# Wide cross-attention: unsplit fp32 weights weighing the values in two column halves, row sums on GpSimd, and one query product for each head pair

## Reference, cut to the stage that changes

The kernel is a whole two-layer decoder. The change is in the cross-attention of the second layer: 16 heads of 64, one key and value head shared by all.

## Time and profile before

| quantity | value |
|---|---|
| time, median of 3 runs | 235.59 us (235.41 to 246.57) |
| profiled execution: its time / span of its slowest core | 234.65 us / 232.9 us |
| granted TensorE clock, 138.5 to 200 us | 1.00 |
| busy in 154.2 to 161 us, about one head pair: TensorE, VectorE, ScalarE, GpSimd | 6.55, 6.28, 3.91, 1.90 us |
| two maxima on VectorE (L1721 x2) in the chain of waits | 1.30 us |
| ScalarE: exponential of 128x512, copy of 128x512, of 128x256 | 684, 594, 384 ns |
| VectorE: low part of queries 64x512; of 64x256 | 694; 428 ns |
| VectorE: reciprocal of 128x4 (L1732) | 184 ns |
| TensorE: two fp32 query products of 256 columns (L738 x4, each product is two entries) | 0.88 us |
| TensorE: a float16 product of 512 columns, from start to start | 0.22 us |
| TensorE: row of maxima (L757 x4); output projection (L798 x4) | 0.38; 0.53 us |
| GpSimd: fp32 product of two 128x512 tiles elsewhere in the kernel (L1255) | 1266 ns |

### The profile page before, as it was taken

One profiled execution on the slowest core, in us unless ns is written; L12 is line 12 of the kernel. 1 busy time (PEld: TensorE's weight loads), 2 busy tenths in 40 slices (PEclk: granted clock), 3 DMA queues, 4 the chain that ended last, 5 costly groups with the idle time before them and its releaser, 6 DMA issues.

```text
span 232.9 us, 5156 instructions; the slowest of 8 cores (229.7 to 232.9 us)
## 1 busy us (share of the span) xinstructions
PE 194.5 (83%) x2128; PEld 139.3 (60%) x2129; DVE 152.2 (65%) x374; ACT 79.3 (34%) x152; POOL 62.2 (27%) x83
## 2 busy tenths in 40 slices
PE   4796888779599777897887767899999999799992
PEld 3484554536336455653646633576767788688892
DVE  7589567294872966755344668889999963462354
ACT  3046671426101521424331136466655541010000
POOL 8973427950161010000001103342123340100001
PEclk9998999999858999999759999999999999889999
DMA  4999991000000000000000000000000000000000
GB/s 101 233 248 336 353 323 43 3 1 3 3 0 0 0 4 0 0 3 0 3 0 3 0 0 3 0 4 3 0 3 0 4 3 3 0 0 3 0 0 23
DMA packets 2039, 9.94 MB, mean 43 GB/s; under 512 B 224, under 2 KB 864, under 8 KB 1760
## 3 DMA queue, kind: packets, MB, share of 16 engines
q1 hardware_dynamic: 2016, 9.61, 14.0%
HBM read 9.48 MB, written 0.13 MB: 41 GB/s over the span
## 4 chain that ended last, share of the span: by engine, by line
PE 53%; DVE 30%; ACT 7%; issue 4%; DMA 3%; POOL 2%; SPq 1%; POOLq 0%; DVEq 0%; ACTq 0%
PE PS L888 6%; DVE NMW L1721 4%; PE PS L473 3%; DVE NMP L1362 3%; DMA R<-in_rows 3%; PE PS L783 3%; PE PS L738 2%; PE PS L401 2%; PE PS L903 2%; PE PS L784 2%; PE PS L554 2%; DVE K L1327 2%; PE PS L447 2%; PE PS L798 2%; PE PS L417 2%
## 5 line engine op out<-in xcount | busy, mean ns | idle before, releaser
L1270 POOL TENSOR_TENSOR AREA<-AREA 128x1024 f16<-128x1024 f32 x8 | 16.8, 2098 | 42.5 <-ACT AREA L1090 42.5
L1090 ACT ACTIVATE AREA<-PS,LN_LIFT 128x512 f32<-128x512 f32 x32 | 20.3, 684 | 15.2 <-PE PS L769 15.2
L1150 POOL TENSOR_TENSOR SM<-SM,powm 128x1 f32<-128x1 f32 (+2 forms) x12 | 7.5, 622 | 66.8 <-DVE SM L1298 66.8
L931 ACT ACTIVATE AREA<-PS,LN_LIFT 128x512 f32<-128x512 f32 (+1 forms) x24 | 15.0, 632 | 24.0 <-PE PS L451 17.9
L401 PE MATMUL PS<-identb 128*128 128x128 bf16 x267 | 20.6, 241 | 2.7 <-POOL identb L1139 2.1
L1721 DVE TENSOR_REDUCE NMW<-PS 128x1 f16<-128x512 f32 x32 | 20.8, 692 | 2.1 <-PE PS L749 1.8
L401 PEld LDWEIGHTS PS<-identb 128*128 128x128 bf16 x267 | 18.9, 110 | 4.8 <-POOL identb L1139 2.1
L1362 DVE TENSOR_REDUCE NMP<-PS 128x4 f16<-128x512 f32 (+2 forms) x24 | 14.2, 626 | 7.4 <-PE PS L418 7.1
L1726 DVE TENSOR_TENSOR AREA<-AREA 128x1024 f16<-128x1024 f32 x8 | 18.9, 2362 | 0.2
L783 PE MATMUL PS<-V,AREA 128*128 128x65 f16 x256 | 17.5, 193 | 0.0
L784 PE MATMUL PS<-V,AREA 128*128 128x64 f16 x256 | 17.5, 194 | 0.0
(11 more groups left out here) (299 smaller groups left out, 416.0 us busy)
## 6 DMA issues: line engine op xcount, KB each, us to landing
W<-in_w SPq DMA_DIRECT2D x1, 3460.0 KB, 30.7
W<-in_w SPq DMA_DIRECT2D x1, 2400.0 KB, 20.9
AREA<-in_convrows SPq DMA_DIRECT2D x1, 768.0 KB, 12.7
AREA<-in_w SPq DMA_DIRECT2D x1, 512.0 KB, 8.6
R<-in_rows SPq DMA_DIRECT2D x1, 512.0 KB, 10.0
W<-in_w SPq DMA_DIRECT2D x1, 416.0 KB, 13.8
W<-in_w SPq DMA_DIRECT2D x1, 259.0 KB, 7.9
W<-in_w SPq DMA_DIRECT2D x1, 256.0 KB, 4.0
```

The lines of the kernel that those rows point to most:

```text
L931: f(PN[:, n % RING, 0:HG * nq], bank(4 + n % 2, 0, HG * nq), func, scale=scale, bias=bias).then_inc(*did("p"))
L1090: f(PX[:, c % 2, kt, :], bank(3 + (NK * c + kt) % 2), ACT.Exp, scale=float(XD) ** -0.5, bias=LN_LIFT[:]).then_inc(*did("px"))
L1270: g_.tensor_tensor(halves(a, 1), a, halves(a, 0), ALU.subtract).then_inc(*did("xlo_pool"))
```

```diff
@@ TensorE
             def wide_q(c):
                 pe.wait_ge(sig["ql"], c)
-                for n in range(2):
-                    h = 2 * c + n
-                    ins = mm(bank(0, n * S, S), weight("xq")[:, h * P:h * P + P], XNT[:], start=True, stop=True)
-                ins.then_inc(sig["xq_ps"], 1)
+                mm(bank(0, 0, S), weight("xq")[:, c * P:c * P + P], XNT[:], start=True, stop=True).then_inc(sig["xq_ps"], 1)
...
-            def wide_weigh(c, head):
-                if head == 0:
-                    pe.wait_ge(sig["xlo"], c + 1)
-                    pe.wait_ge(sig["xlo_pool"], c + 1)
-                    if c:
-                        pe.wait_ge(sig["ox"], c)
-                px = PX[:, c % 2].rearrange("p k n -> p (k n)")
-                for m in (2 * head, 2 * head + 1):
-                    o = bank(5, m * 65, 65)
-                    for kt in range(NK):
-                        for part in (0, 1):
-                            w_ = halves(px, part)[:, kt * 512 + m * P:kt * 512 + m * P + P]
-                            mm(o, w_, V65[:, 0, kt, :], start=kt == 0 and part == 0, stop=False)
-                            ins = mm(o[:, 0:XD], w_, V65[:, 1, kt, 0:XD], start=False, stop=kt == NK - 1 and part == 1)
-                if head:
-                    ins.then_inc(sig["pvx_ps"], 1)
-
-            def wide_out_transpose(c):
-                pe.wait_ge(sig["ox"], c + 1)
-                pe.wait_ge(sig["row"], min(c + 3, NP))
-                for t in range(NT):
-                    ins = tr(bank(6, t * P, P), OX[:, c % 2, t], ident[:])
-                ins.then_inc(sig["oT_ps"], 1)
+            def wide_weigh(c):
+                pe.wait_ge(sig["px"], NK * c + NK)
+                if c:
+                    pe.wait_ge(sig["oT"], c)
+                for kt in range(NK):
+                    for h in range(2):
+                        ins = mm(PS[h * XD:(h + 1) * XD, 5, 0:S], VX[:, kt, :], PX[:, c % 2, kt, h * S:h * S + S],
+                                 start=kt == 0, stop=kt == NK - 1, skip_group_check=True)
+                ins.then_inc(sig["pvx_ps"], 1)
+
+            def wide_sums(c):
+                pe.wait_ge(sig["xsum"], c + 1)
+                for h in range(2):
+                    ins = mm(PS[h * XD:(h + 1) * XD, 5, S:2 * S], ones[:, 0:XD], XS[:, c % 2, h * S:h * S + S], start=True, stop=True)
+                ins.then_inc(sig["den_ps"], 1)
...
-                if 2 <= c:
-                    wide_out_transpose(c - 2)
                 if 1 <= c <= NP:
-                    wide_weigh(c - 1, 0)
+                    wide_weigh(c - 1)
                 if c + 1 < NP:
                     wide_row(c + 1)
                 if 1 <= c <= NP:
-                    wide_weigh(c - 1, 1)
+                    wide_sums(c - 1)
                 if 2 <= c:
                     wide_out(c - 2)
@@ ScalarE
+            def high_halves(c, part, names):
+                for h in range(2):
+                    for to in range(2):
+                        f(QHI[to * XD:(to + 1) * XD, c, h * S + part.start:h * S + part.stop], PS[h * XD:(h + 1) * XD, 0, part], ACT.Copy).then_inc(
+                            *did(names[h] if to else None))
...
             def wide_high(c):
                 act.wait_ge(sig["xq_ps"], c)
-                f(QHI[:, c, :], bank(0), ACT.Copy).then_inc(*did("qh"))
+                high_halves(c, slice(0, S), (None, "qh"))
...
                 if c >= 2 and kt == 0:
                     act.wait_ge(sig["pvx_ps"], c - 1)
+                    act.wait_ge(sig["xsum"], c - 1)
...
-            def wide_oT(c):
-                act.wait_ge(sig["oT_ps"], c + 1)
-                f(OT[:, c, :], bank(6, 0, S), ACT.Copy).then_inc(*did("oT"))
@@ GpSimd
+            def wide_sums(c):
+                if c >= 2:
+                    pool.wait_ge(sig["den_ps"], c - 1)
+                pool.wait_ge(sig["px"], NK * c + 2)
+                g_.tensor_tensor(XS[:, c % 2], PX[:, c % 2, 0], PX[:, c % 2, 1], ALU.add).then_inc(*did())
+                for kt in range(2, NK):
+                    settle()
+                    pool.wait_ge(sig["px"], NK * c + kt + 1)
+                    g_.tensor_tensor(XS[:, c % 2], XS[:, c % 2], PX[:, c % 2, kt], ALU.add).then_inc(*did("xsum" if kt == NK - 1 else None))
+
             for c in range(NP):
-                pool.wait_ge(sig["px"], NK * c + NK)
-                a = PX[:, c % 2].rearrange("p k n -> p (k n)")[:, 1024:2048]
-                g_.tensor_tensor(halves(a, 1), a, halves(a, 0), ALU.subtract).then_inc(*did("xlo_pool"))
+                wide_sums(c)
@@ VectorE
+            def low_halves(c, part, name):
+                for h in range(2):
+                    a = slice(h * S + part.start, h * S + part.stop)
+                    v.tensor_tensor(QX[64:128, c, a], PS[h * XD:(h + 1) * XD, 0, part], QHI[h * XD:(h + 1) * XD, c, a], ALU.subtract).then_inc(
+                        *did(name if h else None))
...
             def wide_low(c):
                 dve.wait_ge(sig["qh"], c + 1)
-                v.tensor_tensor(QX[64:128, c, :], PS[64:128, 0, :], QHI[64:128, c, :], ALU.subtract).then_inc(*did("ql"))
+                low_halves(c, slice(0, S), "ql")
...
-            def wide_low_weights(c):
-                dve.wait_ge(sig["px"], NK * c + 2)
-                a = PX[:, c % 2].rearrange("p k n -> p (k n)")[:, 0:1024]
-                v.tensor_tensor(halves(a, 1), a, halves(a, 0), ALU.subtract).then_inc(*did("xlo"))
-
             def wide_norm(c):
                 dve.wait_ge(sig["pvx_ps"], c + 1)
-                o = bank(5, 0, 260).rearrange("p (h t d) -> p t h d", h=2, t=NT)
-                rec = sm(XREC, 4)
-                v.reciprocal(rec, bank(5, 0, 260).rearrange("p (a d) -> p a d", d=65)[:, :, XD]).then_inc(*did())
-                settle()
-                rb = rec.rearrange("p (h t) -> p t h", h=2)
-                for t in range(NT):
-                    v.tensor_tensor(OX[:, c % 2, t], o[:, t, :, 0:XD], rb[:, t].unsqueeze(2).to_broadcast([P, 2, XD]), ALU.mult).then_inc(
-                        *did("ox" if t == NT - 1 else None))
+                dve.wait_ge(sig["den_ps"], c + 1)
+                v.reciprocal(XR, bank(5, S, S)).then_inc(*did())
+                settle()
+                v.tensor_tensor(OT[:, c, :], bank(5, 0, S), XR, ALU.mult).then_inc(*did("oT"))
...
                 if 2 <= c <= NP + 1:
                     wide_norm(c - 2)
+                if c + 1 < NP:
+                    wide_max(c + 1, 2)
+                    wide_max(c + 1, 3)
                 if c + 2 < NP:
                     wide_low(c + 2)
                 else:
                     wide_ff(c + 2 - NP)
-                if c + 1 < NP:
-                    wide_max(c + 1, 2)
-                    wide_max(c + 1, 3)
-                if c < NP:
-                    wide_low_weights(c)
```

More of the change, by code:

```diff
@@ L126 @@
     [("q2", 128), ("k2", 128), ("v2", 128), ("gq", 64), ("gk", 64), ("gv", 64), ("rout", 128), ("o2", 128)],
-    [("xk", 128), ("xv", 64), ("xq", XH * P), ("xo", XH * XD), ("ff1", 2 * HID), ("ff2", HID)],
+    [("xk", 128), ("xv", 64), ("xq", XH * XD), ("xo", XH * XD), ("ff1", 2 * HID), ("ff2", HID)],
     [("router", NE), ("ugs", 2 * EH), ("downs", 2 * D), ("ug", NE * 2 * EH), ("down", 2 * NE * D)],
@@ L278, in decoder_program @@
         KHX = sb("KHX", [P, SC], F16)
-        V65 = sb("V65", [P, 2, NK, XD + 1], F16)
+        VX = sb("VX", [P, NK, XD])
         QHI = view(1, 0, [NP, 2 * S], F16)
@@ L283, in decoder_program @@
         PX = view(0, 0, [2, NK, 512])
-        OX = sb("OX", [P, 2, NT, 2, XD])
+        XS = VP[1][:].rearrange("p t n -> p (t n)")[:, 0:1024].rearrange("p (b n) -> p b n", b=2)
+        XR = V0[:].rearrange("p t n -> p (t n)")
         OT = view(2, 0, [NP, S])
@@ L728, in first_wide_q @@
                     pe.wait_ge(sig["ql0"], 1)
-                for n in range(2):
-                    ins = mm(bank(0, n * S + t * P, P), weight("xq")[:, n * P:n * P + P], XNT[:, tile(t)], start=True, stop=True)
-                ins.then_inc(sig["xq0_ps"], 1)
+                mm(bank(0, t * P, P), weight("xq")[:, 0:P], XNT[:, tile(t)], start=True, stop=True).then_inc(sig["xq0_ps"], 1)
             def wide_q(c):
                 pe.wait_ge(sig["ql"], c)
-                for n in range(2):
-                    h = 2 * c + n
-                    ins = mm(bank(0, n * S, S), weight("xq")[:, h * P:h * P + P], XNT[:], start=True, stop=True)
-                ins.then_inc(sig["xq_ps"], 1)
+                mm(bank(0, 0, S), weight("xq")[:, c * P:c * P + P], XNT[:], start=True, stop=True).then_inc(sig["xq_ps"], 1)
             def wide_max(c, m):
@@ L744, in wide_max @@
                 if n < 2:
-                    pe.wait_ge(sig["qh0"], 1)
+                    pe.wait_ge(sig["qh0"], n + 1)
                 else:
@@ L753, in wide_row @@
                 pe.wait_ge(sig["xmax"], 4 * c + 4)
-                if c >= 3:
-                    pe.wait_ge(sig["oT"], c - 2)
```

(24 more changed lines are left out.)

## The result

The changed kernel takes 241.06 us (median of 4 runs, 240.53 to 243.3) against 235.53 us before: it is slower, by 5.5 us or 2.3% in these medians. The ratio that is used from here on, 1.031 with a 95% interval of 1.026 to 1.037, compares fast executions only, without the slower state in which the cores of one die show a lower clock, and by it the loss is nearer 7 us. The profiled execution of after has a span of 239.0 us on its slowest core, where before had 232.9 us.

A forecast was written before the change was run, and what follows sets the result against it. The prediction took a dependence loop through the norm, 7.1 us per head pair against 6.89, as the bound. It summed 235.6 + 1.2 (loop) - 0.5 (entry) + 0.5 (tail) to about 237 us, range 231 to 244.

The forecast's parts named there:

- The mechanism of the loop: Per head pair: the next weighing must wait for the norm behind two maxima, making a chain from maxima product to projection.
- The loop's size: Per head pair: the chain with handovers takes 7.1 us against 6.89, about +1.2 us over five or six full pairs.
- the limit of a faster end: TensorE's work for a head pair, 6.1 us, would set the time if the norm were shorter: about 230 us.
- The column halves overlap: TensorE's weighing and sums: two halves overlap, so weighing takes 1.75 us and the sums 0.44 us.
- The rival of 254 us: Column halves do not overlap: weighing and sums cost 2.2 us more per pair, about 254 us; no chance of its own.
- The tail: End of the stage: the longer norm adds about 0.5 us.
- The entry: Start of the stage: ScalarE's four copies add about 1.5 us, the split gives 2 us back; -0.5 us in the sum.
- the missing split: Start of the stage: the split that goes there gives 2 us back.

## Why the prediction was wrong in its likeliest case, and what its range held

The prediction gave 237 us, with 231 to 244 us as its range, "within 2%" as the likeliest verdict at 0.63, and 0.25 for slower by over 2%. The time was 241.06 us and the ratio 1.031: inside the range, but slower.

In what follows the time is cut at the same four instructions in each kernel: the entry runs from the first product of the stage's queries to the first product that weighs the values, the loop from there to the last maxima product, the tail to the end of the stage, and the rest is unchanged work behind it. Values are medians over the eight cores.

**The main cause of the slowdown is the reciprocal on VectorE, which grew from 128x4 (184 ns) to 128x256 (1748 ns) and lies on the path that sets the time of each head pair and of the tail.** With the reciprocal left out the changed kernel took 233.98 us against 234.44 us for the kernel before on the same chip (ratio 0.998, where the change had 1.031). The loop fell from 34.4 to 30.9 us and the tail from 19.3 to 17.5 us; a further 1.4 us of the gain lie behind the stage and are not the reciprocal's. The second cause is the entry into the stage: four copies on ScalarE in place of one, and a TensorE clock that fell while TensorE waited for them. With the old queries put back the kernel took 237.31 us (ratio 1.013), its entry was 19.1 us in place of 23.4, and the loop was unchanged.

- **The mechanism of the loop was right.** The prediction named the chain (maxima product, two maxima, reciprocal, multiply, weighing, row, sums, projection), although the work of TensorE and VectorE, the two nearly full engines, fell; ScalarE's and GpSimd's rose. The reciprocal, scaled by a straight line from two durations to 1.74 us, measured 1.75 us. The Trainium skill, "VectorE: DVE Perf Modes", section "First, the fixed hardware budget", says that the reciprocal is an iterative divide; the trace agrees in kind, 1748 ns for 128x256 where the multiply of the same shape takes 424 ns.
- **The loop's size was too small.** 7.1 us were forecast for a pair and 7.29 measured, against 6.89 before. The weighing took 1.95 us where 1.75 had been put down, the sums 0.58 in place of 0.44 and the projection 0.64 in place of 0.53; the maxima and the row took 0.2 us less than forecast. The loop came to +2.1 us, with +1.2 forecast. TensorE's own work for a pair, put at 6.1 us, measured 6.43 us, so the limit of a faster end was also set too low.
- **The column halves overlap, as forecast.** The 16 entries of the weighing, at 0.22 us each, took 1.95 us; without overlap they would have taken 3.5 us. The rival of 254 us did not come.
- **The tail was mis-sized.** The forecast said +0.5 us; it was +1.8 us. The norms of the last two pairs stand in the chain with 2.2 us each: TensorE has some other work beside them, and then waits 0.97 and 0.43 us. The run without the reciprocal has before's tail of 17.5 us.
- **The entry was wrong in sign, and this is the step that failed most.** The forecast said that ScalarE's copies cost 1.5 us there and the missing split gives 2 us back, so -0.5 us; it was +2.4 us. The gain put down to the split came as forecast: with the old queries put back the entry is 19.1 us at full clock, where before had 21.0 us (that run keeps the new order on VectorE too, so the split's share alone is not shown). The new queries, of which the four copies are the part that stands in the chain, cost 2.3 us (19.1 us with the old ones, 21.4 us with the new ones and the clock held). The clock was missing from the sum: in a stretch of 8 us the granted clock was 0.57, thus mostly at 1.2 GHz in place of 2.4. Before it fell, at 136.6 us, TensorE had been busy for 1.09 of 3.6 us, waiting for ScalarE's copies and VectorE's low parts. Unused products put into these waits brought the clock to 1.00 and the entry from 23.4 to 21.4 us, so the clock cost about 2 us. The Trainium skill, "TensorE: Matmul & The Clock Gate", section "What's actually happening", puts it as "the default state is throttled, and activity releases the throttle"; these two runs agree with it, 0.57 without the products and 1.00 with them. The lower clock was not new here, it became the rule: three of eight cores of the kernel before had it in the entry (22.4 to 23.8 us in place of 21.0), and with the new queries all eight did.
- **Outside the change.** Behind the stage, in unchanged work, the changed kernel took 34.9 us where before took 33.5 us. The long value goes with a granted clock of 0.57 to 0.65 from 4 to 8 us behind the stage's end, on all eight cores of the changed kernel and one of before; the others have 1.00 there. Three kernels with the changed norm in their tails had the short value on five cores (queries put back), six (clock held at the entry) and all eight (norm first). What chooses it was not found, and no term of the forecast held it. That one core of before is its slowest, the one that gives the time, so between the two profiled executions this stretch adds nothing; what it adds to the other executions is open.

On the slowest core of each profiled execution the parts are +2.1 us for the entry, +2.1 for the loop, +1.8 for the tail and 0.0 for the rest, and these are the 6.0 us between the two spans (232.9 and 239.0 us). Loop and tail, where the reciprocal lies, are 3.9 us of them.

Could the norm simply stand elsewhere? With it ahead of the first two maxima, where VectorE has idle time, a pair took 7.69 us instead of 7.29. And the new queries are cheaper with the last maxima ahead of the low part: put into the kernel before with the old order they cost 4.2% (7.91 us for a pair), with the new order 1.4% (7.33 us).

## What to carry to other kernels

When a change lightens the two fullest engines and still adds one long instruction to a chain that runs from one of them to the other and back, walk that chain once around with durations, handovers included, and then walk the first and the last iterations separately: there less work overlaps it. Here leaving out the last two reciprocals, 3.5 us together, shortened the tail by 1.8 us. A normalisation whose sums have been spread over all partitions and columns multiplies the reciprocal's work; here four columns became 256. Wherever a forecast makes TensorE wait several microseconds at a stage's entry, put the price of the lower clock into the sum, read from a row of the same kernel at that clock.

## What the runs showed of the hardware

- Two fp32 products of 64 stationary columns that write different partition halves overlap nearly fully: 8 products, 16 entries, of 256 columns in 1.88 to 1.95 us, where one entry takes 0.22 us from start to start.
- At the lower clock the first pair of fp32 entries after a wait (the query product of 256 columns) took 1.22 us, and 0.70 us at the same place with the clock held; a float16 product of 512 columns took 0.43 us from start to start in place of 0.22.
- ScalarE's copy of 64x256 took as long as one of 128x256 (375 and 384 ns), so working on half the partitions saved nothing: the four copies took 1.57 us, the one of 128x512 that they replace 0.59 us.
- GpSimd's fp32 additions of 128x512 took 1270 to 1279 ns each, and VectorE's reciprocal, which overlaps some of them, stayed between 1745 and 1758 ns.
- The granted clock fell at the entry on all 40 cores of the five traces with the new queries and no added products, and on 6 of the 16 cores of the two traces with the old ones.
